# Two graph attention layers on eight cores: the prologue in another order

### What is the reference?

```python
xp = jnp.einsum('bnd,do->bno', x, W_proj)
xh = xp.reshape(B, N, H, k).transpose(0, 2, 1, 3)
a_src = jnp.einsum('bhnk,hk->bhn', xh, W_att[:, :k])
a_dst = jnp.einsum('bhnk,hk->bhn', xh, W_att[:, k:])
scores = a_src[:, :, :, None] + a_dst[:, :, None, :] + b_att[None, :, None, None]
scores = jax.nn.leaky_relu(scores, negative_slope=NEG_SLOPE)
mask = (A > 0)[:, None, :, :]
scores = jnp.where(mask, scores, NEG_INF)
att = jax.nn.softmax(scores, axis=-1)
out = jax.nn.relu(jnp.einsum('bhij,bhjk->bhik', att, xh))
...
x = _layernorm(x + _L0_gnn_ref(x, adj, L0_gnn_W_proj, L0_gnn_W_att, L0_gnn_b_att), axis=-1)
x = _layernorm(x + _L1_gnn_ref(x, adj, L1_gnn_W, L1_gnn_a1, L1_gnn_a2), axis=-1)
```

### Which lines change?

The turned weights are loaded in halves on both queues, first of all. Identity, select and adjacency loads are reordered, and the upper weights come in the midst of them. ScalarE squares the weight columns before anything else, VectorE converts all eight masks between the reductions of the squares, and five of the eight upper projections run ahead of the attention in banks that are free then; three stay, at slots 0, 2 and 4. GpSimd's sums of the projected tiles move with them.

```diff
-        def high_bank(u):
+        HIGH_BEFORE = 5
+
+        def high_bank(u, t):
+            if u == 0 and t < HIGH_BEFORE:
+                return (misc, acc[3], misc, acc[3], acc[0])[t]
             return wide if layer(u) else misc
...
+        TURNED_DMAS = (2, 1)
...
-        HIGH_AT = [[2 * t for t in range(T)], [17 + 4 * t for t in range(T)],
+        HIGH_AT = [[-1] * HIGH_BEFORE + [0, 2, 4], [17 + 4 * t for t in range(T)],
...
-        SUM_AT = [[s + 3 for s in HIGH_AT[0]], [36 + 3 * t for t in range(T)], *([s + 3 for s in HIGH_AT[n]] for n in (2, 3))]
+        SUM_AT = [[-1] + [3 * t for t in range(1, T)], [36 + 3 * t for t in range(T)], *([s + 3 for s in HIGH_AT[n]] for n in (2, 3))]
...
-            sp.dma_start(ident[:, :], ident_in).then_inc(ident_loaded, 16)
+            sp.dma_start(W_turned[0][:, 0:2, :], W0T[:, 0:2, :]).then_inc(turned_loaded[0], 16)
             for k in range(PAIRS):
                 load_xT(0, k)
-            sp.dma_start(select[:, :, :].bitcast(mybir.dt.uint16), select_in).then_inc(select_loaded, 16)
-            for t in range(T):
+            sp.dma_start(ident[:, :], ident_in).then_inc(ident_loaded, 16)
+            for t in range(ADJ_BUFS):
                 load_adj(0, t)
             sp.dma_start(weight[0][:, :, HIGH], W0[:, :, HALF:D]).then_inc(high_loaded[0], 16)
+            sp.dma_start(select[:, :, :].bitcast(mybir.dt.uint16), select_in).then_inc(select_loaded, 16)
+            for t in range(ADJ_BUFS, T):
+                load_adj(0, t)
             load_x(0)
...
-                act.wait_ge(turned_loaded[l], 16)
-                act.wait_ge(squares_ps, PAIRS * (l + 1) - 1)
+                act.wait_ge(turned_loaded[l], 16 * TURNED_DMAS[l])
                 if l:
+                    act.wait_ge(squares_ps, 2 * PAIRS - 1)
                     act.wait_ge(guard, G_ARGS * (B - 1) + G_A)
...
-            act.dma_start(W_turned[0], W0T).then_inc(turned_loaded[0], 16)
+            act.dma_start(W_turned[0][:, 2:4, :], W0T[:, 2:4, :]).then_inc(turned_loaded[0], 16)
...
+            square_columns(0)
             copy_score_weights(0)
             for k in range(PAIRS):
+                if k == 0:
+                    act.wait_ge(columns_squared, F)
                 square_x(0, k)
                 copy_low(0, PAIR * k)
                 copy_low(0, PAIR * k + 1)
-            square_columns(0)
+            copy_high(0, 0)
+            copy_high(0, 1)
             exponentials(0)
             sign_tile(0, 0)
             sign_tile(0, 1)
+            copy_high(0, 2)
             high_part(0, 0)
             sign_tile(0, 2)
+            copy_high(0, 3)
             high_part(0, 1)
-            for t in range(3, T - V_SIGNS):
-                sign_tile(0, t)
+            sign_tile(0, 3)
+            copy_high(0, 4)
+            sign_tile(0, 4)
...
+            for t in range(ADJ_BUFS):
+                copy_mask(0, t)
             read_squares(0, 0)
+            copy_mask(0, 4)
+            copy_mask(0, 5)
             read_squares(0, 1)
+            copy_mask(0, 6)
+            copy_mask(0, 7)
             read_squares(0, 2)
             read_squares(0, 3)
             guard_a(0)
-            copy_mask(0, 0)
             guard_b(0)
             copy_sT(0)
             guard_top(0)
             guard_c(0)
-            copy_mask(0, 1)
             scale_factors(0)
-            copy_mask(0, 2)
-            for t in range(T - V_SIGNS, T):
-                sign_tile_v(t)
-                copy_mask(0, t - 2)
             for c in range(NCHUNK):
-                if c == NCHUNK - 1:
-                    copy_mask(0, T - 2)
-                    copy_mask(0, T - 1)
+                if c < V_SIGNS:
+                    sign_tile_v(T - V_SIGNS + c)
                 neg_edges(0, c)
-                if c == NCHUNK - 1:
+                if c == 1:
                     low_part_q(0)
                 pos_edges(0, c)
...
-            pe.wait_ge(consts, 2)
-
-
             score_weights(0)
             for t in range(T):
                 project_low(0, t)
+                if t == 1:
+                    pe.wait_ge(consts, 1)
                 if t % PAIR:
                     sum_squares(0, t // PAIR)
 
+            project_high(0, 0)
+            project_high(0, 1)
+            pe.wait_ge(consts, 2)
             guard_turn(0)
             turn_s(0)
             guard_spread(0)
             rows_of_s(0)
             first_rows()
-            rows_of_s(1)
-
-            pe.wait_ge(low_copied, T)
+            pe.wait_ge(high_copied, 1)
+            project_high(0, 2)
+            pe.wait_ge(high_copied, 2)
+            project_high(0, 3)
             pe.wait_ge(guard, G_TOP)
-
-
-            misc_free, wide_free = [(sT_copied, 1)], [(signed_v, V_SIGNS)]
+            project_high(0, 4)
+            pe.wait_ge(high_copied, HIGH_BEFORE)
+
+
+            misc_free, wide_free = [(high_copied, HIGH_BEFORE)], [(signed_v, V_SIGNS)]
...
                         attend(G, it)
+                        if G == 0 and it == 0:
+                            rows_of_s(1)
```

More of the change, by code:

```diff
@@ L492, in copy_high @@
             def copy_high(u, t):
-                bank, q = high_bank(u), graph(u)
+                bank, q = high_bank(u, t), graph(u)
                 act.wait_ge(high_ps, T * u + t + 1)
@@ L968, in project_high @@
                 for k in range(F):
-                    last = nc.tensor.matmul(high_bank(u)[:, 0:HALF], xT_rooms[u][:, t, k, :], weight[layer(u)][:, k, HIGH],
+                    last = nc.tensor.matmul(high_bank(u, t)[:, 0:HALF], xT_rooms[u][:, t, k, :], weight[layer(u)][:, k, HIGH],
                                             start=(k == 0), stop=(k == F - 1))
@@ L986, in score_weights @@
             def score_weights(l):
-                pe.wait_ge(turned_loaded[l], 16)
+                pe.wait_ge(turned_loaded[l], 16 * TURNED_DMAS[l])
                 pe.wait_ge(att_loaded[l], 16)
```

### Where does the old version spend its time?

One profiled execution on the slowest core, in us unless ns is written; L12 is line 12 of the kernel. 1 busy time (PEld: TensorE's weight loads), 2 busy tenths in 40 slices (PEclk: granted clock), 3 DMA queues, 4 the chain that ended last, 5 costly groups with the idle time before them and its releaser, 6 DMA issues.

```text
span 551.0 us, 20016 instructions; the slowest of 8 cores (540.0 to 551.0 us)
## 1 busy us (share of the span) xinstructions
PE 466.4 (85%) x8982; PEld 422.0 (77%) x8982; DVE 436.4 (79%) x764; ACT 366.8 (67%) x496; POOL 265.4 (48%) x337
## 2 busy tenths in 40 slices
PE   2883599999997959799999999899989997878770
PEld 2761488998987949689899998798979886868770
DVE  0008668567799669988698899997997999999995
ACT  0255366766665398788677777999865877978604
POOL 0005249333276253744333685865424959674313
PEclk9995599999987668788888899999999997988895
DMA  8606991112005000000000000000000002110003
GB/s 234 213 1 161 288 311 45 41 40 79 2 10 146 2 3 4 1 3 2 2 2 3 3 3 4 2 2 2 3 3 2 2 4 77 42 40 2 3 4 152
DMA packets 11013, 26.84 MB, mean 49 GB/s; under 512 B 1200, under 2 KB 3376, under 8 KB 10672
## 3 DMA queue, kind: packets, MB, share of 16 engines
q1 hardware_dynamic: 9824, 23.92, 14.2%
q10 hardware_dynamic: 1104, 1.64, 1.0%
HBM read 21.37 MB, written 4.19 MB: 46 GB/s over the span
## 4 chain that ended last, share of the span: by engine, by line
PE 41%; DVE 40%; ACT 7%; issue 5%; DMA 3%; POOL 3%; ACTq 0%; POOLq 0%; DVEq 0%
PE acc L946 20%; PE wide L982 9%; DVE neg L709 8%; DVE pos L716 7%; PE misc L969 5%; DVE sums L732 4%; ACT neg L464 4%; DMA weight<-in_W 3%; DVE xs L788 3%; DVE o L757 3%; DVE total L742 3%; DVE y_parts L722 2%; PE wide L969 2%; DVE xs L771 2%; PE acc L982 2%
## 5 line engine op out<-in xcount | busy, mean ns | idle before, releaser
L464 ACT ACTIVATE neg<-s_ps,sd 128x1024 fp8e4<-128x1024 f32 x253 | 267.1, 1121 | 53.2 <-PE s_ps L919 53.2
L946 PE MATMUL acc<-y_parts,pos 128*128 128x65 f16 x4096 | 186.0, 200 | 24.5 <-DVE pos L716 15.8
L946 PEld LDWEIGHTS acc<-y_parts,pos 128*128 128x128 fp8e4 x4096 | 165.8, 102 | 44.8 <-DVE pos L716 17.6
L946 PE MATMUL acc<-y_parts,neg 128*128 128x65 f16 x4096 | 182.1, 199 | 0.0
L946 PEld LDWEIGHTS acc<-y_parts,neg 128*128 128x128 fp8e4 x4096 | 157.0, 101 | 0.0
L384 POOL TENSOR_TENSOR y<-h_ones,uvpq 128x260 f32<-128x260 f32 x128 | 118.0, 947 | 80.8 <-DVE y_parts L722 60.5
L709 DVE SCALAR_TENSOR_TENSOR neg<-neg,mask 128x512 int32<-128x512 int32 x128 | 96.2, 752 | 19.3 <-ACT neg L464 18.7
L716 DVE TENSOR_TENSOR pos<-neg,mask 128x512 int32<-128x512 int32 x128 | 108.9, 851 | 2.9
L392 POOL TENSOR_TENSOR y_parts<-y,y_parts 128x260 f16<-128x260 f32 x64 | 55.2, 882 | 69.6 <-ACT y_parts L472 69.6
L732 DVE TENSOR_TENSOR sums<-acc,uvpq 128x390 f32<-128x390 f32 (+1 forms) x97 | 49.1, 506 | 39.4 <-PE acc L946 39.1
L982 PE MATMUL wide<-weight,xT 128*128 128x272 f32 x160 | 46.6, 440 | 1.8 <-DMA weight<-in_W 1.8
(11 more groups left out here) (113 smaller groups left out, 439.0 us busy)
## 6 DMA issues: line engine op xcount, KB each, us to landing
adj_rows<-in_adjT SPq DMA_DIRECT2D x16, 512.0 KB, 8.4
xs<-in_x SPq DMA_DIRECT2D x8, 512.0 KB, 8.8
out_x<-xs SPq DMA_DIRECT2D x8, 512.0 KB, 2.9
xT<-in_xT SPq DMA_DIRECT2D x4, 512.0 KB, 11.8
xs<-in_xT SPq DMA_DIRECT2D x4, 512.0 KB, 14.8
weight<-in_W SPq DMA_DIRECT2D x3, 512.0 KB, 18.4
neg<-in_W0T ACTq DMA_DIRECT2D x1, 1024.0 KB, 9.4
adj_rows<-in_W1T SPq DMA_DIRECT2D x1, 1024.0 KB, 5.3
```

The lines of the kernel that those rows point to most:

```text
L464: nc.scalar.activation(neg[G % 2][:, t, :], s_ps[:, :], ACT.Sign, bias=sd[graph(u)][:, t, H + h:H + h + 1], saturate=False).then_inc(signe ...
L946: last = nc.tensor.matmul(acc[bank % ACCS][:, at:at + KD], edge[:, t, cols], y_parts[G % 2][:, k, t, part], start=(t == 0 and part == 0), ...
```

### What were the times without the change?

| | us |
|---|---|
| median of 3 runs (548.91 to 550.99) | 550.93 |
| the profiled execution's own time | 553.0 |
| its span on the slowest core (540.0 to 551.0 over the cores) | 551.0 |
| TensorE busy (PE) | 466.4 (85%) |
| VectorE busy (DVE) | 436.4 (79%) |
| ScalarE busy (ACT) | 366.8 (67%) |
| GpSimd busy (POOL) | 265.4 (48%) |

### What was expected?

TensorE was taken to bound the kernel once attention runs, a serial prologue until then. Gains of 8 to 9 us at attention's start and 7 in the first two heads sum to 15.5, less 2.5 for the clock: 538 us, range 530 to 546.

### What happened to the run time?

Change in run time: -0.77%.

The changed kernel takes 547.21 us (median of 6 runs, 543.15 to 548.8) against 550.88 (548.91 to 552.08): ratio 0.9923, 95% interval 0.9901 to 0.9945. That is 3.7 us, where 13 were forecast, and outside the forecast range of 530 to 546. The ratios here leave out executions in which a die's cores ran over 1% longer at a lower clock than the other's; the medians contain them.

What follows compares the result with a forecast made beforehand.

Steps and rivals of the forecast that it cites:

- Both queues to themselves: Prologue loads: turned weights alone on both queues, lower weights directly after; first lower projection near 14.5 instead of 19.4, about 5 us.
- The guard's turn 5.5 us earlier: Prologue guard chain: turn near 37.5 instead of 42.77 us, provided the second four adjacency tiles land by then.
- the squares of the weight columns: Prologue, path before the guard's turn: about 3 us of squaring move into idle time.
- two upper projections: Prologue, in front of the guard's turn: at 1.81 us each they take the squares' place, costing 3.6 us.
- Late adjacency tiles: Prologue, VectorE: would hold two square reductions and the guard; with the throttle, could cost 18 us, ending at 554; slower 0.03.
- The first attention product near 53 us: End of prologue: mask copies leave VectorE's last stretch, upper projections enter; start moves from 61.69 to about 53, gain 8 to 9.
- 7 us in the first two heads: First two heads: five fewer upper projections remove 10.4 us of TensorE; VectorE and ScalarE need some 11 a head, so 7 counted.
- The clock takes 2.5 us back: Whole kernel: prologue loses a rest of nearly 20 us at half clock, so 2.5 us are taken off the gain.
- a throttle that comes earlier and deeper: Clock: together with late adjacency tiles could cost 18 us and end at 554 us; chance of slower 0.03.

### Why was the prediction wrong?

The main cause: with five upper projections ahead of the attention, TensorE's clock falls to 0.812 of full speed for about 160 us, from 46.5 to 48.6 us on in the traces, on nearly half of the cores, and the kernel's time is that of its slowest core. In the kernel before this stretch is rare (11 of 256 cores, told by a mean clock of 0.85 to 0.90) and began, in the one trace that has it, at 157 us; with the change 44 of 96 cores have it (a core of each execution counted for itself), in 11 of 12 executions at least two cores. In one execution of the changed kernel a core without it ended at 530.5 us and a core with it at 540.1. Over all executions cores without it end at a median of 533.5 us and those with it at 542.6: 9.1 us. With the upper projections put back into the attention, and everything else as changed, no core of 32 had the stretch and the kernel took 540.1 us, a gain of 2.0%, beside 0.8% for the changed kernel in the same batch.

The stretch is not all of it. A core can also stand at half clock for 17 us near 171 us (last section), and in 3 of the 12 executions such a core, without the stretch, was the slowest (541.1 to 542.9 us). The one execution in which no core had the stretch still took 543.15 us. Cores with neither (mean clock above 0.926) gained 9.3 us over those of the kernel before (542.1 to 532.8), where 15.5 were forecast ahead of the clock's share; about 4 of the 6 us between them are the transfers' gain, which hardly came.

"TensorE: Matmul & The Clock Gate" of the Trainium skill (section "Seeing it yourself") describes such a state: a peak-current limiter that takes a whole die to 13/16 of the clock once three of its cores run dense matmuls, and it advises to budget 1.95 GHz for sustained dense matmuls on all cores. The level agrees with the trace (0.812). The extent doesn't here: the stretch came by pairs of neighbouring cores, with the other pair of the same die at 1.00, 52 of 96 cores didn't have it, and all eight cores of the second trace of the kernel before ran the attention at 1.00 for over 100 us on end.

Point by point:

- **"Both queues to themselves": the turned weights near 7 us, the first lower projection near 14.5.** Failed: on the slowest core it started at 19.38 instead of 19.44 us, and the medians of the eight cores moved by 0.7 us in one pair of traces and 0.9 in another, where 5 were forecast. The lower weights stayed on the same queue behind as many packets as before. The halving of the turned weights cut their rows, so 128 packets of 8 KB became 128 of 4 KB, and over the whole execution the queue has 1104 packets in both kernels, with 1.64 and 1.12 MB. Two fences, queues from 11 to 19.4 us (packets, MB, share of 16 engines' time), of before and of after:

```profile
q1 hardware_dynamic: 653, 2.12, 81.4%
q10 hardware_dynamic: 646, 0.45, 20.1%
```

```profile
q1 hardware_dynamic: 614, 1.78, 66.4%
q10 hardware_dynamic: 581, 0.43, 20.5%
```

  The queues get a packet each in turn, nearly one for one; the lower weights come in packets of 1 KB, the other queue's x and adjacency in 4 KB, so the other queue (q1) moves over four times the bytes. Of the turned weights, the half on the queue of small transfers landed at 10.4 us, the half on the other at 6.8; the work waits for both. The Trainium skill says it in "DMA: Bandwidth & Descriptors" (section "Queues, rings and completion order"): each engine takes turns between queues by the packet. The trace agrees (646 against 653).
- **The guard's turn 5.5 us earlier.** It came 0.7 earlier on the slowest core and 1.8 in the median of the cores. The forecast's own terms (5 for the transfers, 3 for the squares of the weight columns, less 3.6 for two upper projections) add up to 4.4 and not to 5.5. On the slowest core the piece from the last reduction product to the turn (38.58 to 42.77 us, 2.8 of its 4.2 us the squares) did leave the path, and the two projections took 3.5 us in its place; what was missing is the transfers' 5 us. Without upper projections ahead the turn came at 37.0 to 39.5. Late adjacency tiles didn't hold it: TensorE was busy for all 14.00 us from 28 to 42.
- **The first attention product near 53 us.** It started at 53.01. The number held by luck: 15.5 us were forecast from the turn to this product and it took 10.9 (18.9 before), and the turn was 4.6 us later than forecast. But as a measure of gain it was the wrong event: its first tile was finished at 58.7 instead of 63.6 us, 4.9 earlier and not 8.7, since VectorE was busy without a gap from 50.9 to 57.3 us with the edges and sign tiles that were still to be made. With the masks put back late, the first product started over 7 us later, and the third head's scores only about 3.5 us later.
- **7 us in the first two heads.** Held as far as the fourth head: on the slowest core its scores came 11.4 us earlier, 4.9 at the first tile and 6.5 behind it, part of them already at 0.81 of the clock. But little of it lasted. On cores without the stretch, five projections ahead brought these scores 8 us earlier than none ahead (80.8 to 84.1 against 89.5 to 92.3 us), and the end 2.4 us earlier (533.5 against 535.9, medians over all executions); where the rest went stays open.
- **The clock takes 2.5 us back.** This is the step that failed and decided the result: the clock took back 9.1 us on a core that had the stretch. With only the transfers' 4 us missing, the forecast would have been about 542 us, inside its range. The forecast did name a throttle that comes earlier and deeper, as half of an unlikely way to a loss; of that, the earlier part came true. The prediction reckoned with a rest lost and a slow drift of the mean. What the trace of before had to say was there to be read: two of its eight cores had a mean clock of 0.882 while the rest had 0.92 to 0.94, and they were the slowest. That is a state which a core has or hasn't. Right behind the prologue, where TensorE has hardly a gap, five heads took 89.0 us with it and 81.4 without. In the kernel before, in the one trace that has it, it came at 157 us, where VectorE shares the limit (busy for 36.62 of 40 us, TensorE for 36.06), and its two cores ended at 551.0 against 540.0 to 547.0 for the others.

What stays open: what exactly trips it. Neither the transfers are needed (it came at 48 us behind 13 us with 2 GB/s) nor the masks (it came with them put back behind the guard); both were not taken away in one kernel, and whether they make it more frequent is open, as with the transfers held only 6 of 32 cores had it. Five upper projections ahead gave it to 44 of 96 cores, two to 4 of 32 (on another chip), none to 0 of 32. That fits a longer run of fp32 products without a rest, which is argued and not shown; a rest of TensorE with all five kept ahead wasn't tried.

### What carries over to other kernels?

Read the clock core by core before pricing TensorE work that is moved, and ask what it does on all eight cores at once: filling the last idle stretch of a prologue with dense fp32 products can cost more in the heads behind it (9.1 us on a core here) than it gains at the end (2.4 us here). Judge each part of a change by an event that can't run ahead of its inputs (the scores of a later head), not by the first product, which only starts to wait. And before splitting a transfer over queues, count packets: in this prologue the load with 1 KB rows, beside one with 4 KB rows, got under a fifth of the bytes (0.45 of 2.57 MB), and halving the rows of the load in front of it took away bytes and no packets.

### What did the runs show of the hardware?

- A stretch at 0.812 of the clock lasts about 160 us (157.6 to 316.6, 48.4 to 209 us), whether TensorE is busy or not: it went on through a window in which TensorE was busy for 0.70 of 5.00 us. In every trace that has it, it came to neighbouring cores in pairs (0 and 1, 2 and 3, ...).
- A second, unforeseen gain lies at the end of the first unit, where TensorE's work thins out for a moment. On some cores the clock stands at 0.5 (1.2 GHz) for 17 us there, on others for short pieces. TensorE has work there all the same: on core 1 below it was busy for 16.00 of 16.00 us from 164 to 180 us, at 0.50. Two cores of one execution of the changed kernel, core 1 (span 541.2 us) and then core 5 (530.5 us), neither with the stretch at 0.812:

```profile
100.00:160.00 60.00, 57.11 (x1027) 50.93 (x1026) 48.13 (x82) 40.94 (x60) 23.45 (x28) 1.00 0.15 49
160.00:185.00 25.00, 22.30 (x368) 21.93 (x365) 16.04 (x32) 8.57 (x12) 11.10 (x15) 0.66 0.10 37
```

```profile
100.00:160.00 60.00, 54.95 (x1040) 49.15 (x1038) 48.03 (x82) 41.74 (x60) 24.45 (x29) 1.00 0.21 64
160.00:185.00 25.00, 21.19 (x460) 20.82 (x460) 16.54 (x32) 12.90 (x22) 13.79 (x19) 0.86 0.01 2
```

  Cores with a mean clock from 0.915 to 0.926, where the 17 us stood in the traces of the kernel before and the changed one, were 122 of 256 in the kernel before, 12 of 96 in the changed one and 0 of 32 without upper projections ahead. Where no core has the stretch at 0.812 they set the time in the kernel before, in 24 of 25 executions (546.9 to 550.6 us). The phase in which a core comes to that place seems to decide it; that is argued, not shown.
